# A transformer layer on eight cores: preparation in one sweep of 512-key groups, attention pair by pair in 912-column score tiles, with the projections of later pairs between

**Trace summary.** The page is one execution under the profiler, slowest core; times in us unless marked ns, Lnnn a source line. Parts: engine busy times, 40 slices in busy tenths (PEclk is TensorE's granted clock), DMA queues, the critical chain, the costliest instruction groups (busy, mean ns, idle before and its releaser), DMA issues.

```text
span 4853.8 us, 66243 instructions; the slowest of 8 cores (4830.9 to 4853.8 us)
## 1 busy us (share of the span) xinstructions
PE 3425.1 (71%) x23524; PEld 1424.2 (29%) x23524; DVE 936.0 (19%) x1306; ACT 2462.3 (51%) x3305; POOL 39.7 (1%) x57
## 2 busy tenths in 40 slices
PE   0033877765676668888788888788887888886887
PEld 0021335442332222222322223222223222242433
DVE  1144334434444310000000000000000000004421
ACT  0001000001001058899698888888897898882000
POOL 0000000000000000000000000000000000000000
PEclk9999987777787789999599997799995999977898
DMA  6641220002222221010200001200112101011011
GB/s 210 203 143 43 99 93 14 14 25 103 85 83 76 105 78 36 27 36 27 79 31 32 27 28 44 70 27 27 36 34 73 36 27 36 27 36 52 1 52 70
DMA packets 110056, 284.24 MB, mean 59 GB/s; under 512 B 14274, under 2 KB 34802, under 8 KB 107700
## 3 DMA queue, kind: packets, MB, share of 16 engines
q1 hardware_dynamic: 57428, 193.58, 12.2%
q10 hardware_dynamic: 45008, 61.23, 3.4%
q0 software_dynamic: 7312, 25.20, 1.7%
HBM read 210.34 MB, written 69.60 MB: 58 GB/s over the span
## 4 chain that ended last, share of the span: by engine, by line
PE 36%; ACT 35%; issue 10%; DVE 8%; DMA 8%; SPq 1%; ACTq 1%; POOL 1%; DVEq 0%; POOLq 0%
ACT SCR L1008 30%; PE PS L812 6%; PE PS L786 3%; PE PS L774 3%; PE PS L647 2%; PE PS L662 2%; PE PS L823 2%; ACT SCR L927 2%; PE PS L589 2%; ACT SCR L1013 2%; PE PS L757 2%; DVE SCR L338 1%; PE PS L856 1%; PE PS L635 1%; PE PS L872 1%
## 5 line engine op out<-in xcount | busy, mean ns | idle before, releaser
L1008 ACT ACTIVATE SCR<-PS,gbC 128x1024 bf16<-128x1024 f32 x2048 | 2063.6, 1287 | 241.6 <-PE PS L812 241.6
L812 PE MATMUL PS<-A,SCR 64*128 64x512 bf16 (+1 forms) x5120 | 941.8, 357 | 426.6 <-ACT SCR L1008 281.9
L823 PE MATMUL PS<-SCR 128*64 128x512 bf16 (+1 forms) x5120 | 980.7, 379 | 11.9 <-ACT SCR L1008 9.6
L812 PEld LDWEIGHTS PS<-A,SCR 64*128 64x128 bf16 x5120 | 317.2, 95 | 1012.1 <-issue 970.0
L522 DVE RECIPROCAL stg<-PS 128x512 f32<-128x512 f32 (+1 forms) x20 | 56.0, 2798 | 2432.0 <-PE PS L841 2432.0
L841 PE MATMUL PS<-SCR,ones 128*1 128x512 bf16 (+1 forms) x5120 | 457.3, 347 | 0.0
L823 PEld LDWEIGHTS PS<-SCR 128*64 128x64 bf16 x5120 | 296.6, 111 | 521.5 <-issue 490.8
L589 PE MATMUL PS<-ident,SCR 128*128 128x128 bf16 (+1 forms) x656 | 82.0, 305 | 344.1 <-DVE SCR L338 344.1
L927 ACT ACTIVATE SCR<-SCR 128x1024 bf16<-128x1024 f32 x48 | 50.7, 1057 | 533.0 <-DVE stg L505 496.0
L1013 ACT ACTIVATE SCR<-PS,gbC 128x64 bf16<-128x64 f32 x1024 | 254.4, 310 | 56.0 <-PE PS L812 53.0
L621 PE MATMUL PS<-B,A 128*128 128x128 f32 x192 | 52.2, 428 | 263.3 <-DMA A<-f_wr 168.7
(11 more groups left out here) (108 smaller groups left out, 2400.4 us busy)
## 6 DMA issues: line engine op xcount, KB each, us to landing
SCR<-kT_d SPq DMA_DIRECT2D x160, 512.0 KB, 4.4
SCR<-x_rest SPq DMA_DIRECT2D x12, 2048.0 KB, 8.2
v_d<-stg ACTq DMA_DIRECT2D x64, 256.0 KB, 2.0
kT_d<-stg ACTq DMA_DIRECT2D x128, 128.0 KB, 1.7
SCR<-v_d POOLq DMA_DIRECT2D x32, 512.0 KB, 10.9
x_sb<-x_ownh SPq DMA_DIRECT2D x1, 8192.0 KB, 29.2
A<-w_wqk SPq DMA_DIRECT2D x8, 1024.0 KB, 6.9
A<-w_qk SPq DMA_DIRECT2D x8, 1024.0 KB, 6.4
```

The costliest lines, as they stand in the source:

```text
L812: i = e.matmul(PS[:, 1024 * s + 512 * h_i:1024 * s + 512 * h_i + iw], SCR[r:r + 64, base:base + 128], A16[r:r + 64, c0:c0 + iw], start=Tru ...
L823: e.matmul(PS[64 * h_i:64 * h_i + 64, 512 * (4 + s):512 * (4 + s) + iw], SCR[:, c0:c0 + 64], SCR[:, 1024 * slot + iw * h_i:1024 * slot + i ...
L1008: e.activation(out=SCR[:, 1024 * slot:1024 * slot + 1024], in_=PS[:, 1024 * s:1024 * s + 1024], func=AF.Exp, bias=gbC[:, j:j + 1], scale=1 ...
```

**Timings so far.**

| | us |
|---|---|
| time, median of 2 runs (range) | 4851.52 (4848.68 to 4854.37) |
| the profiled execution's own time | 4855.38 |
| its span, slowest core (cores from 4830.9) | 4853.8 |
| PE busy / weight load busy | 3425.1 (71%) / 1424.2 (29%) |
| ACT busy | 2462.3 (51%) |
| DVE busy | 936.0 (19%) |
| chain that ended last | PE 36%, ACT 35%, issue 10%, DVE 8%, DMA 8% |
| DMA traffic | 284.24 MB, mean 59 GB/s |
| granted TensorE clock, all cores | 0.868 to 0.871 of full speed |

**Reference program.**

```python
# x: (2, 8192, 1024) f32; 16 heads of 64; windows of 64 tokens
def attn(x):                                   # x is already layer-normed
    v = x @ w_v + b_v
    wq, wk = split(x @ w_wqk + b_wqk)          # windowed, per head
    wout = softmax(wq @ wk.T / 8 + w_bias) @ v # inside each window of 64
    q, k = split(x @ w_qk + b_qk)              # global, per head, all 8192 keys
    out = softmax(q @ k.T + g_bias) @ v        # g_bias depends on the key alone
    return (wout + out) @ w_out + b_out
def ffn(x):                                    # x_prev: x shifted by one token
    r = sigmoid((mu_r * x + (1 - mu_r) * x_prev) @ W_r.T)
    k = (mu_k * x + (1 - mu_k) * x_prev) @ W_k.T
    return r * (relu(k) ** 2 @ W_v.T)
x = x + attn(layernorm(x))
x = x + ffn(layernorm(x))
```

**Change tried.** The kernel is written anew.

- Weights go from DRAM straight to bf16 in SBUF with casting DMAs of GpSimd; FFN matrices come transposed from the host; mixing with mu is done on activations, not on weights.
- One sweep over 16 groups of 512 keys makes layer norm (bn_stats), the transposed x (kept in DRAM), V of the first four pairs (V of all eight for the first 4 groups), K and Q of pair 0, and, for the first 4 groups, windowed attention, whose output is held in SBUF and projected together with the global one.
- The key bias exp(g_bias - max) is multiplied into V and into the summing column; ScalarE adds a constant bias.
- Attention goes over 8 pairs, 9 chunks of 228 queries and 32 tiles of 912 columns (two key blocks x two heads x 228), with 3 score tiles in PSUM and 6 exponentiated ones in SBUF. TensorE works in steps of up to 3 tiles.
- K and Q of the next pair, and V of pairs 4 to 7 during pairs 0 to 3, are made in 195 units, cut over the steps, with 32-column weight tiles into bank 7.
- The tail computes in groups of 512 tokens.

```diff
-ICH = [(0, 512), (512, 512), (1024, 512), (1536, 512), (2048, 64)]
+CW, NCH = 228, 9
+PLACES = (((3, 4), (4, 4)), ((5, 6, 7), (3, 3, 2)), ((8, 9, 10), (3, 3, 2)), ((11, 12), (4, 4)))
+def step_tiles(k):
+    return range(3 * k, min(3 * k + 3, TPC))
 ...
-for j in range(NJ):
-    if j + 1 < NJ:
-        scores(0, j + 1)
-    values(0, j)
-    if j + 1 < NJ:
-        scores(1, j + 1)
-    values(1, j)
-    for hh in range(4):
-        i = e.matmul(PS[32 * hh:32 * hh + 1, 512 * 6:512 * 6 + iw],
-                     ones16[:, 0:1], SCR[:, c0:c0 + iw], ..., tile_position=(0, 32 * hh))
+def tensor_score(e, p, c, t, i):
+    for kb in range(2):
+        for h in range(2):
+            o = 1024 * (i % 3) + 512 * h + CW * kb
+            m = e.matmul(PS[:, o:o + CW], kT[64 * h:64 * h + 64, k0:k0 + 128],
+                         qT[64 * h:64 * h + 64, qs:qs + CW],
+                         start=True, stop=True, tile_position=(64 * h, 0))
+def tensor_values(e, n):
+    for t in ts:
+        for kb in range(2):
+            for q in range(4):
+                a = 912 * (i % 6) + 456 * (q // 2) + CW * kb
+                m = e.matmul(PS[32 * q:32 * q + 32, 3072:3072 + CW],
+                             Vp[:, v0 + 32 * q:v0 + 32 * q + 32], Pr[:, a:a + CW],
+                             ..., tile_position=(0, 32 * q))
+        for q in range(4):
+            a = 912 * (i % 6) + 456 * (q // 2) + CW * (q % 2)
+            m = e.matmul(PS[32 * q:32 * q + 32, 3072 + CW:3072 + 2 * CW],
+                         f16[:, kb:kb + 1].broadcast_to((128, 32)), Pr[:, a:a + CW],
+                         ..., tile_position=(0, 32 * q))
+def tensor_unit(e, u, c0, c1):
+    for c in range(c0, c1):
+        for q in range(4):
+            i = e.matmul(o, w, x, start=(c == 0), stop=(c == 7), tile_position=(0, 32 * q))
+def tensor_attention(e):
+    for n in range(NP * BPP + 1):
+        for t in step_tiles(k):
+            tensor_score(e, p, c, t, TPP * p + TPC * c + t)
+        if n > 0:
+            tensor_values(e, n)
+        for (u, c0, c1) in STEPS[n]:
+            tensor_unit(e, u, c0, c1)
+        if k == 2 and n > BPC:
+            tensor_sums(e, n // BPC - 1, n + 1)
 ...
-e.activation(out=SCR[:, 1024 * slot:1024 * slot + 1024],
-             in_=PS[:, 1024 * s:1024 * s + 1024], func=AF.Exp, bias=gbC[:, j:j + 1], scale=1.0)
+a = e.activation(out=Pr[:, 912 * (i % 6):912 * (i % 6) + 912].rearrange("p (h m) -> p h m", h=2),
+                 in_=bank(2 * (i % 3), 2).rearrange("p (h m) -> p h m", h=2)[:, :, 0:456],
+                 func=AF.Exp, bias=-CSH, scale=1.0)
```

More of the change, by code:

```diff
@@ L37 @@
-WTILES = [(64 + 256 * i, 256) for i in range(8)] + [(0, 64)]
-ICH = [(0, 512), (512, 512), (1024, 512), (1536, 512), (2048, 64)]
-LN_FIRST = [0] + [17 + 4 * i for i in range(12)] + [65]
+WS = 64
+O_TOK = 2048
+CSH = 20.0
+NG, NOWN = 16, 4
+NP = 8
+CW, NCH = 228, 9
+NQ = CW * NCH
+TPC = 32
+BPC = 11
+TPP, BPP = TPC * NCH, BPC * NCH
+V2G = {0: (13, 14, 15), 1: (10, 11, 12), 2: (7, 8, 9), 3: (4, 5, 6)}
+PLACES = (((3, 4), (4, 4)), ((5, 6, 7), (3, 3, 2)), ((8, 9, 10), (3, 3, 2)), ((11, 12), (4, 4)))
@@ new lines, in step_tiles, with pair_units @@
+def step_tiles(k):
+    return range(3 * k, min(3 * k + 3, TPC))
+def pair_units(p):
+    out = []
+    for g in range(NG):
+        if p < NP - 1:
+            out.append(("k", g, 0))
+            if g < NOWN:
+                out.append(("q", g, 0))
+            if g == NOWN:
+                out.append(("h", g, 0))
+        if p < 4 and g in V2G[p]:
+            for j in range(4):
+                out.append(("v", g, j))
+    return out
+UNITS = [pair_units(p) for p in range(NP)]
+UBASE = [sum(len(UNITS[q]) for q in range(p)) for p in range(NP + 1)]
@@ new lines, in place_steps @@
+def place_steps():
+    steps = [[] for _ in range(NP * BPP + 2)]
+    for p in range(NP):
+        n = len(UNITS[p])
+        for i in range(n):
+            pl = i * (4 * NCH - 1) // n
+            ks, cnt = PLACES[pl % 4]
+            c0 = 0
+            for k, m in zip(ks, cnt):
+                steps[p * BPP + (pl // 4) * BPC + k].append((UBASE[p] + i, c0, c0 + m))
+                c0 += m
+    return steps
+STEPS = place_steps()
+UNIT_OF = [u for p in range(NP) for u in [(p,) + t for t in UNITS[p]]]
@@ new lines, in unit_no, with units_before, v2_store @@
+def unit_no(p, kind, g):
+    return UBASE[p] + UNITS[p].index((kind, g, 0))
+def units_before(n):
+    return sum(1 for s in STEPS[:n] for (_, _, c1) in s if c1 == 8)
+UDONE = [0]
+for _s in STEPS:
+    UDONE.append(UDONE[-1] + sum(1 for (_, _, c1) in _s if c1 == 8))
+SU = [26 * g for g in range(5)] + [127 + 5 * i for i in range(12)]
+NSU = SU[16]
+FILL = ((12, 13, 14), (15, 16, 17), (18, 19), (20,), (21,), (22,), (23,), (24,), (25,), ())
+def v2_store(p, g):
+    return 20 + 3 * p + V2G[p].index(g)
@@ L58, in build_program @@
[L58 to L66, removed]
+        ("x_k", [L, D], F32),
@@ L94, in sem @@
+        BO16 = BO.bitcast(BF16)
+        vd16 = vd.bitcast(BF16)
         def sem(name):
             return en(nc.semaphore(name))
[L97 to L131, removed]
+        s_cst = sem("s_cst")
+        s_gm, s_gmt, s_f, s_ini = sem("s_gm"), sem("s_gmt"), sem("s_f"), sem("s_ini")
+        s_eps, s_f16 = sem("s_eps"), sem("s_f16")
+        s_x = [sem("s_x%d" % i) for i in range(4)]
+        s_wv0, s_wv1, s_ww0, s_ww1 = sem("s_wv0"), sem("s_wv1"), sem("s_ww0"), sem("s_ww1")
@@ L136, in bank @@
             return PS[:, 512 * b:512 * (b + w)]
[L138 to L165, removed]
@@ L304, in vector_ln @@
[L304 to L317 removed]
+        XS = (Vpf[:, 0:4096], Vpf[:, 4096:8192], Ef[:, :], kTf[:, 4096:8192])
@@ new lines, in x_slot, with x_use, x_blk @@
+        def x_slot(g):
+            return g % 2 if g < 4 else g % 4
+        def x_use(g):
+            return sum(1 for q in range(g) if x_slot(q) == x_slot(g))
+        def x_blk(g, j):
+            return XS[x_slot(g)][:, 1024 * j:1024 * (j + 1)]
+        XN = [qT[:, NQ:NQ + 1024], qT[:, NQ + 1024:NQ + 2048]]
+        wwq = kT[:, 8192:16384]
+        wwk = E[:, :]
+        lqk = (Fb, Pr)
+        PL = [Pr[:, 4096:4608], Pr[:, 4608:5120]]
+        lvb = (wkq[:, 2048:4096], BO16[:, :])
+        XL = [vd16[:, 0:512], vd16[:, 512:1024]]
@@ new lines, in vector_sweep @@
+            e.tensor_scalar(out=omr[:, :], in0=mur[:, :], scalar1=-1.0, scalar2=1.0,
+                            op0=AL.mult, op1=AL.add)
+            e.tensor_scalar(out=omk[:, :], in0=muk[:, :], scalar1=-1.0, scalar2=1.0,
+                            op0=AL.mult, op1=AL.add)
+            e.tensor_copy(out=idf[:, :], in_=idb[:, :]).then_inc(s_ini, 1)
+            e.reduce_max(out=gm[:, 0:1], in_=gbs[:, :], axis=AX.X).then_inc(s_gm, 1)
+            for j in range(4):
+                vector_stats(e, 0, j)
@@ new lines, in vector_sweep @@
+            e.wait_ge(s_gmt, 1)
+            e.reduce_max(out=gm[0:1, 1:2], in_=bank(6)[0:1, 0:128], axis=AX.X).then_inc(s_gm, 1)
+            vector_rstd(e, 0)
+            for j in range(4):
+                vector_stats(e, 1, j)
+            e.wait_ge(s_gmt, 2)
+            e.tensor_scalar(out=gm[:, 2:3], in0=bank(6)[:, 128:129], scalar1=-1.0, scalar2=None,
+                            op0=AL.mult).then_inc(s_gm, 1)
+            e.wait_ge(s_f, 1)
+            e.tensor_copy(out=f16[:, :], in_=fex[:, :]).then_inc(s_f16, 1)
@@ new lines, in vector_sweep @@
+            vector_rstd(e, 1)
+            for g in range(NOWN):
+                u0 = SU[g]
+                for j in range(4):
+                    vector_v(e, u0 + j, g, j, 0, True)
+                for i in range(8):
+                    vector_lp(e, u0 + 4 + i, g, 0, i)
+                    if i % 2 == 1:
+                        vector_stats(e, g + 2, i // 2)
+                for s in range(10):
+                    for f in FILL[s]:
+                        if f < 20:
+                            vector_lp(e, u0 + f, g, 1, f - 12)
+                        elif f < 24:
+                            vector_v(e, u0 + f, g, f - 20, 1, True)
+                        elif f == 24:
+                            vector_k(e, u0 + f, g)
+                        else:
+                            vector_q(e, u0 + f, g)
+                    if s == 6:
+                        vector_rstd(e, g + 2)
+                    if 1 <= s <= 8:
+                        vector_lnorm(e, 8 * g + s - 1)
@@ new lines, in vector_sweep @@
+            g, u0 = NOWN, SU[NOWN]
+            for j in range(4):
+                vector_v(e, u0 + j, g, j, 0, j == 3)
+            for i in range(16):
+                e.wait_ge(s_um, u0 + 4 + i + 1)
+                if i == 0:
+                    e.wait_ge(s_ls, 32)
+                e.tensor_scalar(out=Fb[:, 64 * i:64 * (i + 1)], in0=bank((u0 + 4 + i) % 3)[:, 0:64],
+                                scalar1=bwqk[:, i:i + 1], scalar2=None, op0=AL.add).then_inc(s_ev, 1)
+            e.wait_ge(s_um, u0 + 21)
@@ new lines, in vector_opev @@
+        def vector_opev(e, g, i):
```

(240 more changed lines are left out.)

1651 lines of the change are left out of this document (751 added, 900 removed).

**After the run.** Faster: a run takes 42.9% less time than it did.

| | before | after |
|---|---|---|
| time, median (range), us | 4851.52 (4848.68 to 4854.37) | 2778.33 (2771.67 to 2865.02), 11 runs |
| ratio after to before, 95% interval | | 0.5712 (0.5694 to 0.5731) |
| span, slowest core | 4853.8 | 2772.4 |
| PE / weight load / ACT / DVE busy | 3425.1 / 1424.2 / 2462.3 / 936.0 | 2438.8 / 1429.4 / 2243.6 / 799.2 |
| granted TensorE clock | 0.868 to 0.871 | 0.981 to 0.984 |

The forecast was 3400 us (3130 to 3800). In what follows the times of single runs are of undisturbed ones.

What follows compares the result with a forecast made beforehand. The prediction took ScalarE's exponentials (floor 2120 us) to bound attention, with TensorE near that pace: 2430 us with short waits and a lower clock. Sum: 600 ahead + 2430 attention + 370 tail = 3400 us, range 3130 to 3800.

Steps and rivals of the forecast that it cites:

- the stage ahead of attention: Sweep before attention: some 1300 dense matmuls (290 us), windowed attention, first loads and eviction chains, estimated at 600 us against 1758.
- the exponentials: ScalarE in attention: 2304 exponentials of 912 columns at 0.92 us each, a floor of 2120 us.
- waits and a lower clock: Attention: allowance, with short waits, that takes it from ScalarE's floor of 2120 us to 2430 us.
- the tail: After attention: about 130 banks of eight matmuls, 230 us kept, the rest overlapped; 370 us against 478.
- the place of the gain: Ahead of attention: the estimate of 600 us saves 1150 us, all on the path.
- What it named there: Ahead of attention: weight preparation and most DRAM round trips dropped; K and Q of seven pairs and much of V moved.
- TensorE's price per matmul in attention: Attention: 228 columns about 64 ns, 1.03 us per tile, 2370 us; 6240 unit matmuls at 88 ns; 2910 at worst.
- near ScalarE's pace: Attention: one tile form through dozens of matmuls, so TensorE expected near ScalarE's pace, 2430 us, rather than 2910 at worst.
- The row with 64 columns: Profile of the kernel before: 56 ns per matmul, one of two prices that gave about 64 ns for 228 columns.
- the row with 512 columns: Profile of the kernel before: four matmuls in four column tiles take 0.35 us, 88 ns each.
- The rival on the slower side: Attention: all 43,100 matmuls cost 102 ns, attention 4400 us, kernel 5370 us; slower by over 2% given 0.02.

**Why the prediction was right in direction and wrong in size.**

The kernel takes 2774 to 2778 us where 4852 were measured and 3400 (3130 to 3800) forecast.

**Main cause of the outcome.** The work ahead of attention shrank from 1758 to 468 us, 62% of the saving, and the projections that were moved into attention are almost hidden there: with three quarters of that work left out the kernel takes 2708 us, only 66 less. Attention itself went from 2618 to 2017 us, since it stands at ScalarE's pace (busy 1921 of 2017 us) and that pace got faster: 397 us are exponentials (2318 to 1921), the other 204 are idle time of ScalarE (300 to 96).

**Where the 627 us between forecast and measurement lie.** Every term of the sum was too high: the stage ahead of attention by 132 us (600, measured 468), the exponentials by 199 (2120, measured 1921), what the prediction added to them for waits and a lower clock by 214 (310, measured 96), the tail by 82 (370, measured 288). No single one of them carries the time out of the range, whose lower end is 270 us under the forecast.

**Direction and the place of the gain: right.** The prediction put the larger gain ahead of attention (1758 to 600 us, measured 468). What it named there is only partly shown by runs: the old kernel with weights cast by DMA, in order of use and without the product with mu, ran 4671 to 4683 us, some 175 less; V started 270 us earlier in it, but its casts of the FFN matrices, issued at 391 us, then held up the load of the weights for windowed attention (98.7 us to land instead of 9.8). The rest is read from the two traces. The largest part is the 12 groups of 512 further keys, 54 us each against 10.9: a third of the matmuls (most of the others went into attention), layer norm of the next group under them, and a clock of 0.97 in the stage instead of 0.78 in these groups. It was not separated by a run.

**The step that failed: TensorE's price per matmul in attention.** The prediction took 64 ns for a matmul of 228 columns, so 1.03 us per score tile of 912 columns (16 matmuls), and 88 ns for one of 512 columns in the projections; from that it put TensorE "near ScalarE's pace" and added 310 us to ScalarE's 2120. Measured: 0.53 us per tile (33 ns per matmul) and 61 ns, so by this estimate 1600 us for tiles and projections, against 1921 of exponentials. Groups of four column tiles with 228 columns followed each other every 0.10 us. The prices went wrong in three ways. The row with 64 columns (56 ns) comes from a stretch at half clock (1.2 instead of 2.4 GHz), which could be seen in the windows view of the kernel before:

```profile
core 1: us, PE busy (x) PEld busy (x) DVE busy (x) ACT busy (x) POOL busy (x), PEclk, DMA share, GB/s
4340.00:4370.00 30.00, 28.73 (x360) 18.09 (x356) 0.00 (x0) 29.68 (x121) 0.00 (x0) 0.50 0.11 37
```

That row is also busy time, which counts a group until its last matmul has ended; the next group starts sooner, here 0.15 us after four matmuls whose busy time is 0.22:

```profile
4370.01 0.22 PE L841 MATMUL PS<-SCR,ones 128*1 128x64 bf16 x4
4370.16 0.24 PE L812 MATMUL PS<-A,SCR 64*128 64x64 bf16 x2
```

(In proportion to the columns, 56 and 88 ns give 67 ns at 228 columns, not 64; that slip is small.) And both rows hold a change of tile form, which the prediction did see but discounted by feel; the row with 512 columns stands at full clock (granted 1.00 from 2300 to 2304.5 us), so for it this is the whole error, 0.35 us per group of four instead of 0.24. With TensorE's steps cut from three tiles to one, all else as changed, a tile took 0.71 us instead of 0.53, some 0.14 us per change of form. The kernel took 83 us more, and with the projections TensorE then set the pace (busy for 2039 of 2107 us of attention). The Trainium skill (TensorEngine Tiling (Array Packing), Key Properties) says that "Changing tiling mode (not just tile) drains the TensorE"; this case agrees in that each change cost some 0.14 us.

**A second term mis-sized: the exponential.** The prediction took 0.92 us for 912 columns from the two shapes of the kernel before (1024 and 64 columns), a floor of 2120 us. Both had the key bias as a column in SBUF. The change multiplies the key bias into V and gives ScalarE a constant. With the column put back an exponential takes 0.917 us, just the forecast price, and the kernel 2918 us; with the constant 0.834 us. The 83 ns are worth 191 us of ScalarE and 144 of the kernel. The Trainium skill (ScalarE: Activation LUTs, What ACT_TABLE_LOAD costs) states some 93 ns per pointer operand; the run shows 83 back to back. Of ScalarE's 397 us less in attention (2318 to 1921) the other 206 are fewer instructions (2304 for 3072; before, 1024 of them were of 64 columns at 0.248 us) and 3% fewer columns.

**Waits and clock.** The waits came out shorter than allowed for: 105 us for scores, where it was 295 before, over 20 chunk ends with a division and clearing of banks. No run tells what the third score tile in PSUM has to do with that. "A lower clock" did not come: 0.99 in attention against 0.89 before. With TensorE busy for 90% of the stage the clock stood at its higher level nearly throughout.

**The tail**, 370 us forecast, took 288 against 478. No run was made on it. The traces show the FFN's first two products at half the matmuls (512 instead of 1024, as mu is applied to activations) and a clock of 0.95 instead of 0.86.

**Why 32-column units.** With full 128-column weight tiles in the projection units the kernel took 2791 to 2804 us, 17 more in the one run in which no core had a lower clock: the busy time is the same, and one more change of form, 0.11 us in the timeline, comes in where a unit stands. That detail helps, but little.

**The rival on the slower side**, every matmul at 102 ns because nothing overlaps (5370 us), fell with the timeline: 25 to 61 ns.

**What to carry to other kernels.**

Before a matmul's price is taken from a row, ask which clock that stretch had and how many changes of tile form it holds, and take the pace from start to start instead of busy time: here a score tile was priced at 1.03 us where it took 0.53. A stage that one engine paces at 95% is the place to put work of another engine, in pieces: three quarters of 195 projection units cost the end only 66 us here. On the pacing engine look at each operand of its one instruction, since 83 ns times 2304 are 191 us of ScalarE, and 144 of them reached the kernel's time. When traffic is moved out of one stage, look at which load it then stands beside.

**What the runs showed of the hardware.**

- In a wait of 13.9 us for the first load of V, with TensorE idle, its clock fell to half, and it stayed there for the next two steps, as windows of the kernel after show (clock 0.50, then 1.00; columns as above). A tile of values and sums took 0.56 us there (489.25 to 489.81) instead of 0.31 (491.43 to 491.74):

```profile
472.00:485.00 13.00, 0.00 (x0) 0.00 (x0) 0.00 (x0) 1.58 (x2) 4.21 (x8) 0.50 0.96 303
486.00:490.00 4.00, 4.00 (x72) 2.90 (x68) 0.00 (x0) 1.95 (x3) 0.00 (x0) 0.50 0.80 326
491.00:495.00 4.00, 4.00 (x114) 2.81 (x114) 0.00 (x0) 3.86 (x5) 0.00 (x0) 1.00 0.00 0
```

- Four 32-column weight tiles with 512 columns stream in 0.24 us, as one full tile does (busy 306.7 and 304.5 us for the same projections).
- Large casting DMAs from DRAM to DRAM delay the loads beside them: with nine issued at the start the first loads landed at 243 us, with one at 51, with none at 35; with five issued at 391 us a load of eight times 512 KB took 98.7 us to land instead of 9.8.
